# Where the first 4-bit units are unpacked, and the order of the delta layer's gate chain

**Trace summary.** The page is one execution under the profiler, slowest core; times in us unless marked ns, Lnnn a source line. Parts: engine busy times, 40 slices in busy tenths (PEclk is TensorE's granted clock), DMA queues, the critical chain, the costliest instruction groups (busy, mean ns, idle before and its releaser), DMA issues. The chain is left out here.

```text
span 1010.0 us, 12899 instructions; the slowest of 8 cores (996.0 to 1010.0 us)
## 1 busy us (share of the span) xinstructions
PE 819.4 (81%) x4167; PEld 611.0 (60%) x4167; DVE 642.0 (64%) x1404; ACT 487.9 (48%) x974; POOL 297.7 (29%) x362
## 2 busy tenths in 40 slices
PE   3559956688889798897998888998568994889987
PEld 2124423457875577766687666896346883667776
DVE  3989987588645877557776568653336665157631
ACT  4466623665556555556556365543213333225532
POOL 3684510168740457603558017000200000000000
PEclk9779997699999999999999989999788997789998
DMA  6000003003000030000020030000578000200000
GB/s 198 1 0 1 1 1 109 1 1 105 22 1 21 1 105 23 1 21 1 22 85 22 2 91 1 1 1 1 147 286 281 1 1 2 92 1 1 1 2 11
DMA packets 17298, 42.02 MB, mean 42 GB/s; under 512 B 7376, under 2 KB 8688, under 8 KB 15184
## 3 DMA queue, kind: packets, MB, share of 16 engines
q1 hardware_dynamic: 15568, 30.86, 9.6%
q0 software_dynamic: 1664, 10.34, 3.0%
HBM read 36.67 MB, written 0.26 MB: 37 GB/s over the span
## 5 line engine op out<-in xcount | busy, mean ns | idle before, releaser
L1772 DVE SCALAR_TENSOR_TENSOR dr_qkv<-bank,dr_cw,dr_qkv 128x511 f32<-128x511 f32 (+2 forms) x96 | 71.2, 746 | 9.2 <-ACT dr_qkv L1464 6.9
L1653 POOL TENSOR_SCALAR_AFFINE_SELECT dr_L<-dr_L 128x512 f32<-128x512 f32 x16 | 10.1, 634 | 222.6 <-DVE dr_L L1790 222.6
L1194 PE MATMUL bank<-dr_W,dr_X 128*128 128x128 f32 x384 | 53.5, 283 | 23.8 <-DVE dr_W L1820 23.7
L1194 PEld LDWEIGHTS bank<-dr_W,dr_X 128*128 128x128 f32 x384 | 48.1, 192 | 37.7 <-DVE dr_W L1820 34.3
L1526 ACT ACTIVATE dr_X<-bank 128x256 f32<-128x256 f32 x96 | 35.5, 382 | 70.6 <-PE bank L1180 70.6
L1130 PE MATMUL bank<-xn_fm,dr_wq 128*128 128x512 f32 x128 | 63.0, 620 | 2.4 <-DVE dr_A L1803 2.4
L1680 POOL COPY dr_Lc<-dr_L 128x256 f32<-128x256 f32 x96 | 52.9, 597 | 8.7 <-PE bank L1184 8.7
L765 PE MATMUL bank<-e_part,e_w 128*128 128x512 f32 (+1 forms) x200 | 53.6, 414 | 0.8 <-DVE shared L931 0.8
L530 POOL TENSOR_TENSOR ma_dbx<-ma_u,ma_b_row 128x512 f32<-128x512 f32 x32 | 43.6, 1370 | 34.7 <-DVE ma_h L632 34.7
L1332 PE MATMUL bank<-dr_wo,dr_o 128*128 128x256 f32 x128 | 34.7, 418 | 16.5 <-DVE dr_o L1915 16.5
L632 DVE TENSOR_TENSOR_SCAN ma_h<-ma_da,ma_dbx 128x512 f32<-128x512 f32 x32 | 45.8, 1430 | 2.3 <-POOL ma_dbx L530 1.3
(11 more groups left out here) (384 smaller groups left out, 2297.1 us busy)
## 6 DMA issues: line engine op xcount, KB each, us to landing
e_w<-in_e_w POOLq DMA_DIRECT2D x4, 1328.0 KB, 14.7
dr_wq<-in_dr_wq SPq DMA_DIRECT2D x4, 1024.0 KB, 6.8
e_w<-in_e_w POOLq DMA_DIRECT2D x1, 2560.0 KB, 24.0
e_w<-in_e_w SPq DMA_DIRECT2D x1, 2048.0 KB, 11.4
dr_wg<-in_dr_wg SPq DMA_DIRECT2D x4, 512.0 KB, 7.9
dr_wo<-in_dr_wo SPq DMA_DIRECT2D x4, 512.0 KB, 4.2
mla_wo<-in_mla_wo SPq DMA_DIRECT2D x1, 2048.0 KB, 10.5
mla_wqn<-in_mla_wqn SPq DMA_DIRECT2D x1, 1536.0 KB, 9.1
```

The costliest lines, as they stand in the source:

```text
L1194: last = pe.matmul(ps[WB[j]][:, HW + q * P:HW + (q + 1) * P], X[:, j, q, :], W[:, j, of_pair(q)], start=True, stop=True)
L1772: ins = dve.scalar_tensor_tensor(out=qkv[:, i, n:], in0=ps[TILE[i]][:, 0:S - n], scalar=cw[:, i, 3 - n:4 - n], in1=qkv[:, i, n:], op0=ALU. ...
```

**Starting point.**

| what | before |
|---|---|
| timed, median (lowest to highest) | 1015.44 us (1013.32 to 1057.64) |
| the profiled execution's own time; its span | 1011.7 us; 1010.0 us |
| spans of the eight cores | 996.0 to 1010.0 us |
| stretch 0 to 57.8 us (start of the first layer): VectorE, ScalarE, GpSimd busy | 40.45, 31.23, 31.78 us |
| stretch 57.8 to 149 us (scans): VectorE, ScalarE, GpSimd busy | 83.92, 47.13, 41.75 us |
| stretch 149 to 203 us (start of the delta layer): VectorE, ScalarE, GpSimd busy | 34.03, 28.77, 4.67 us |
| granted clock in the three stretches | 0.81, 0.95, 0.66 |

**Task.**

```python
# layer 0
dt = softplus(dt_x @ W_dt.T + b_dt)
h  = exp(dt * A)_t * h + (dt * B * x)_t        # a scan over time, then y = h . C
# layer 1, attention part
beta = sigmoid(x @ w_beta.T)
alpha = exp(-exp(log_A) * softplus(x @ w_alpha.T + dt_bias))
qkv = silu(causal_conv4(x @ w_qkv.T))          # then the delta rule, driven by alpha and beta
# layer 1, MLP part: code -> value
LUT = [0, .5, 1, 1.5, 2, 3, 4, 6, -0, -.5, -1, -1.5, -2, -3, -4, -6]
W = LUT[code] * scale_of_its_block_of_32
```

**Patch.** Units 0 and 1 are still taken and prepared in the first layer, but ScalarE makes two partial tiles of each instead of three, and VectorE combines them in four operations (`whole_unit`); GpSimd makes none there. Units 2 and 3 go to the start of the delta layer: taken by VectorE ahead of its gates, prepared by ScalarE (one after the gates, one between the third and the fourth projection's first tap), combined by GpSimd after the rows of sums. `conv(0)` moves from the middle of the gate chain to its end.

```diff
+def halve_unit(act, v, u):
+    act.wait_ge(nv["sgn"], u + 1)
+    act.activation(v["hi4"][:, u, :], v["m"][:, u, :], ACT.Copy, scale=0.5)
+    act.activation(v["sgn"][:, u, :], v["sg"][:, u, :], ACT.Copy, scale=-0.25, bias=1.0).then_inc(nv["part"], 1)
+def whole_unit(dve, v, u, st):
+    nv, to = v["sig"], v["wgt"][:, 0, u, :]
+    half, sgn = v["hi4"][:, u, :], v["sgn"][:, u, :]
+    dve.wait_ge(nv["part"], u + 1)
+    st.mark(dve.tensor_tensor(sgn, sgn, v["scale"][:, 0, :], ALU.mult))
+    st.link(dve.scalar_tensor_tensor(out=to, in0=half, scalar=2.0, in1=half, op0=ALU.max, op1=ALU.add))
+    st.link(dve.scalar_tensor_tensor(out=to, in0=to, scalar=6.0, in1=to, op0=ALU.max, op1=ALU.add))
+    dve.scalar_tensor_tensor(out=to, in0=to, scalar=8.0, in1=sgn, op0=ALU.subtract, op1=ALU.mult).then_inc(nv["done"], 1)
-EARLY_UNITS = 4
+EARLY_UNITS = 2
...
 # first layer, ScalarE
-                unpack_unit(act, packed, 0, 0)
-                unpack_unit(act, packed, 0, 1)
+                for unit in range(EARLY_UNITS):
+                    halve_unit(act, packed, unit)
...
                 logarithm(1)
-                unpack_unit(act, packed, 0, 2)
                 row_of_b(0)
                 silu(0)
                 row_of_b(1)
-                unpack_unit(act, packed, 0, 3)
...
 # first layer, GpSimd
-                finish_unit(pool, packed, 0, 0)
-                pool.wait_ge(packed["sig"]["done"], 1)
...
-                pool.wait_ge(sig["rest2"], 1)
-                for unit in range(1, EARLY_UNITS):
-                    finish_unit(pool, packed, 0, unit)
...
 # first layer, VectorE
-                take_unit(dve, packed, 0, 0)
-                take_unit(dve, packed, 0, 1)
+                for unit in range(EARLY_UNITS):
+                    take_unit(dve, packed, 0, unit)
+                for unit in range(EARLY_UNITS):
+                    whole_unit(dve, packed, unit, eo)
...
-                take_unit(dve, packed, 0, 2)
                 join(0)
                 hidden(0)
-                take_unit(dve, packed, 0, 3)
                 join(1)
...
 # delta layer, ScalarE
                         gates_and_rates()
+                        unpack_unit(act, packed, 0, EARLY_UNITS)
                         act.wait_ge(sig["cw_in"], 16)
                         tap(0)
                         tap(1)
                         decay_of_start()
                         tap(2)
+                        unpack_unit(act, packed, 0, EARLY_UNITS + 1)
                         tap(3)
...
 # delta layer, GpSimd
+                pool.wait_ge(pre["crow"], 1)
+                for u in range(EARLY_UNITS, NEXT):
+                    finish_unit(pool, packed, 0, u)
...
 # delta layer, VectorE
-                dve.wait_ge(pre["part"], 16 * len(steady))
+                for u in range(EARLY_UNITS, NEXT):
+                    take_unit(dve, packed, 0, u)
...
                         gates()
-                        dve.wait_ge(sig["cw_in"], 16)
-                        conv(0)
                         rates()
                         running_sums()
                         rows_of_sums()
                         decay_of_start()
-                        for i in range(1, QK):
+                        dve.wait_ge(sig["cw_in"], 16)
+                        dve.wait_ge(pre["part"], 16 * len(steady))
+                        for i in range(QK):
                             conv(i)
```

More of the change, by code:

```diff
@@ L249, in finish_unit @@
 def finish_unit(pool, v, turn, u):
-    nv, n, nib, r_ = v["sig"], turn * NV_UNITS + u, u % 2, u % 2
+    n, nib, r_ = turn * NV_UNITS + u, u % 2, u % 2
+    nv, m = v["sig"], n - EARLY_UNITS
     to = (v["wgt"], v["wup"], v["wdn"])[u // 2][:, turn % 2, nib, :]
@@ L254, in finish_unit @@
     pool.tensor_copy(to, v["m"][:, r_, :]).then_inc(nv["mag"], 1)
-    pool.wait_ge(nv["mag"], n + 1)
+    pool.wait_ge(nv["mag"], m + 1)
     pool.wait_ge(nv["part"], n + 1)
     pool.tensor_tensor(to, to, v["hi4"][:, r_, :], ALU.add).then_inc(nv["v1"], 1)
-    pool.wait_ge(nv["v1"], n + 1)
+    pool.wait_ge(nv["v1"], m + 1)
     pool.tensor_tensor(to, to, v["hi6"][:, r_, :], ALU.add).then_inc(nv["v3"], 1)
@@ L261, in finish_unit @@
                        ).then_inc(nv["v2"], 1)
-    pool.wait_ge(nv["v3"], n + 1)
-    pool.wait_ge(nv["v2"], n + 1)
+    pool.wait_ge(nv["v3"], m + 1)
+    pool.wait_ge(nv["v2"], m + 1)
     pool.tensor_tensor(to, to, v["sgn"][:, r_, :], ALU.mult).then_inc(nv["done"], 1)
-EARLY_UNITS = 4
+def halve_unit(act, v, u):
+    nv = v["sig"]
+    act.wait_ge(nv["sgn"], u + 1)
[10 more added lines that the diff above has]
+EARLY_UNITS = 2
 def mamba_and_experts(nc, g, d, E, M, weights, packed):
@@ L998, in delta_rule_and_mlp @@
         mb = lambda n, s, t=F32: ctx.enter_context(nc.sbuf_tensor("nv_" + n, s, t))
+        NEXT = EARLY_UNITS + 2
         wgt, wup, wdn = (packed[n] for n in ("wgt", "wup", "wdn"))
@@ L1579, in beside_first @@
                     def beside_first(s):
-                        if gi == 0 and 1 <= s <= NU - EARLY_UNITS:
-                            unpack_unit(act, packed, 0, EARLY_UNITS + s - 1)
+                        if gi == 0 and 1 <= s <= NU - NEXT:
+                            unpack_unit(act, packed, 0, NEXT + s - 1)
                         if s <= 1:
@@ L1689, in _ @@
                     if gi == 0:
-                        for u in range(EARLY_UNITS, NU):
+                        for u in range(NEXT, NU):
                             finish_unit(pool, packed, 0, u)
@@ L1863, in beside_first @@
                             conv(s + 2)
-                        if gi == 0 and s < NU - EARLY_UNITS:
-                            take_unit(dve, packed, 0, EARLY_UNITS + s)
+                        if gi == 0 and s < NU - NEXT:
+                            take_unit(dve, packed, 0, NEXT + s)
                     def v_tok(c):
```

**Estimate beforehand.** The prediction took VectorE, slowed by GpSimd, to set the first layer's scan start. Gains of 15.3 us less 0.8 gave about 14.5 us, or 1.4%: 1001 us, 8 times in 10 between 994 and 1008.

**Effect.** The kernel now needs 1.5% less time.

The kernel with the change took 998.8 us (median; 995.21 to 1009.21, four executions) beside 1014.38 us (1012.03 to 1057.64) of the kernel before on the same chip. The ratio is 0.9848 with a 95% interval of 0.9823 to 0.9874: faster by 12.8 to 18.0 us. In the longest execution of each kernel (1009.21 and 1057.64 us) some cores had a lower granted clock, and the ratio leaves these two out. The profiled execution took 999.97 us, and its slowest core spanned 998.2 us.

What follows compares the result with a forecast made beforehand.

Steps and rivals of the forecast that it cites:

- VectorE sets the start of the scans, and its operations are slowed by GpSimd: First layer, 21.36 us to first scan at 57.77: VectorE almost without pause, slowed beside GpSimd; scans about 15 us sooner.
- The two prices: VectorE's full-tile SBUF operations in the first layer: 0.68 us while GpSimd rests, 1.64 us while it combines a unit.
- The joins: Two joins of seven VectorE operations, first layer: from 9.1 and 9.2 us to 5.0 each, 8.3 us gained.
- The two series: Two series of four VectorE operations, first layer: from 5.4 and 5.9 us to 2.7 each, 5.9 us gained.
- VectorE's own work for two units in idle time: Ahead of 21.36 us: eight new operations, 5.8 us, nearly all within 7.86 us idle, ending about 0.5 us late.
- Two takings of codes out of the stretch: First layer before the scans: taking two units out of the codes leaves VectorE's stretch, 1.6 us.
- the forecast 15.3 us: Summed gain of the forecast, before 0.8 us is subtracted; the scans were to start about 15 us sooner.
- The delta layer: Layer receiving units 2 and 3 and the moved convolution: forecast cost 0.5 to 1 us.
- ScalarE's second unpacking: Delta layer, ahead of the decays: 2.0 us of new work meets 1.72 us idle, costing about 0.5 us.
- The convolution taken out of the gate chain gains almost nothing: Delta layer: the chain's matmul waits behind four projections, running at 169.86 us whether input is ready at 169.4 or 165.6.
- The named way to no gain: Delta layer: GpSimd's two units slow twelve convolutions by 0.9 us each, 11 us, plus 4 us of ScalarE's unpacking: 1016 us.

**Why the prediction held, and which of its terms did not.**

The main cause of the measured outcome: GpSimd no longer reads SBUF beside VectorE's two logarithm series and joins in the first layer, so VectorE's operations with two SBUF inputs (tiles in the on-chip memory that both engines read) take 0.69 us where they took 1.64, and the scans, which start when VectorE is done, start 13.84 us sooner (57.27 to 43.43 us, medians of the eight cores). Nothing later gives it back: a core's span ends 14.55 us sooner. With GpSimd's combining of units 2 and 3 alone put beside the joins again, and VectorE's and ScalarE's part of it held in place, the scans start 8.65 us later (44.52 to 53.17 us): 7.4 us by slower operations, 1.25 us by waiting for GpSimd's queue. With VectorE's combining of units 0 and 1 given back to GpSimd they start 3.5 us later, although GpSimd is then idle for 9.8 us before its next input. The two parts sum to 13.2 us if the whole move of units 2 and 3 is counted (53.17 less 43.43, 9.7 us).

Point by point:

- "VectorE sets the start of the scans, and its operations are slowed by GpSimd": right. Nine additions on GpSimd that nothing waits for delayed the scans by 6.45 us, with GpSimd idle for 6.04 us or more behind them.
- The two prices, 0.68 us for an operation while GpSimd rests and 1.64 us while it combines: both held, but the row read for the first does not show GpSimd at rest. VectorE's operation at 37.00 us stands beside GpSimd's copy of a unit, which took 1.34 us there and 0.74 elsewhere, and the next operation took 0.98 us. The row that shows the price is the one at 38.73 us, which begins in GpSimd's idle 0.96 us, and the joins with GpSimd's units gone have 0.69 us. In the kernel before:

```profile
36.82 1.34 POOL L254 CAST nv_wup<-nv_m 128x512 f32<-128x512 int32 x1 [4.36 <-DVE nv_m L234]
...
37.72 0.98 DVE L81 TENSOR_TENSOR ma_wz<-ma_lz,ma_wz 128x512 f32<-128x512 f32 x1
...
38.73 0.69 DVE L82 TENSOR_TENSOR ma_wz<-ma_wz,ma_dt 128x512 f32<-128x512 f32 x1
...
39.12 1.43 POOL L257 TENSOR_TENSOR nv_wup<-nv_wup,shared 128x512 f32<-128x512 f32 x1 [0.96 <-ACT shared L246]
```

- The joins, forecast to shrink from 9.1 and 9.2 to 5.0 us each: 5.0 and 5.8 us in the profiled core, 7.5 us gained where 8.3 were forecast. The second meets GpSimd's multiplication for the first scan, which could not start so early before (1.45 us for one operation).
- The two series, forecast to shrink from 5.4 and 5.9 to 2.7 us each: this term was too large. They took 3.9 and 3.1 us. The times before cover five operations each, two with one input and three with two, and the 2.7 us are four times 0.68; undisturbed, the five take 3.06 us. GpSimd's second small subtraction falls on the first series, as it did before (23.93 us): three operations 2.98 us in place of 2.15. Gained 4.3 us where 5.9 were forecast.
- VectorE's own work for two units in idle time, forecast to end 0.5 us late: the first series began 1.2 us later (22.05 against 20.88 us; 20.89 with the units given back to GpSimd). One of the eight operations took 1.52 us beside GpSimd's first subtraction. On four of the eight cores VectorE was done 0.23 us before its input came from ScalarE, so more than its own work set the start there.
- Two takings of codes out of the stretch, forecast 1.6 us: 1.3 us by the step from routing to the first join, which shrank by 0.67 us for one of them.
- Left out of the sum: GpSimd's backlog before, 1.25 us of waiting ahead of the first scan, which is gone, and a small operation between the series that took 0.69 us and takes 0.17. Together: the forecast 15.3 us, less 1.6 (series), 0.8 (joins), 0.7 (late start) and 0.3 (takings), plus 1.25 and 0.5, is 13.7 us; measured were 13.84. So the forecast gain of 14.5 us came near the measured one in part by luck: terms too large by 3.4 us stood against 1.75 us left out and a cost of 0.8 us in the delta layer that did not come.
- The delta layer, forecast to cost 0.5 to 1 us: this step failed, by little. ScalarE's second unpacking was put at 2.0 us against an idle 1.72 us, with about 0.5 us lost. Its three operations overlap and take 1.75 us, and the idle time, which is 1.72 or 1.93 us by core, holds them: the decays follow the start of TensorE's decay rows by 0.43 to 0.65 us, before as after. The stretch to the first triangle took 43.1 us before and 42.6 after; kernels with the same delta layer took 41.3 to 42.8 us, so these 0.5 us are not a gain that is shown.
- The convolution taken out of the gate chain gains almost nothing, as TensorE's projections stand ahead of the chain's matmul: right within 0.5 us. With the convolution put back the kernel took 999.22 us, and the matmul stood 9.12 us behind the first projection (median of the cores), as without it (9.23 us). On cores whose projections were fast the matmul did wait for the chain, 8.92 us at the least, where 8.4 us was the least without the convolution.
- The named way to no gain, that GpSimd slows the twelve convolution operations by 0.9 us each, did not happen: they took 0.75 us each beside it. They read one input from PSUM. The Trainium skill (SBUF — State Buffer, Who interferes with whom) says that a VectorE instruction with at most one SBUF input, outside its two-port modes, does not contend with GpSimd, and by that rule they are not slowed; the 0.75 us agree, as do the 0.69 and 1.64 us of the operations with two.

The forecast of 1001 us and the measured 998.8 us differ by less than the interval of the ratio, 5.2 us wide. What the 1.8 us between the shift of the first scan, 13.84 us, and the difference of the timed medians, 15.6 us, are stays open; the timed interval, 12.8 to 18.0 us, holds both.

**What to carry to other kernels.**

Price an operation of VectorE with the operation of GpSimd beside it, by shape and by where its inputs lie: the same line taking 0.69 us in one place and 1.64 in another shows the cost before any experiment does. Work moved off GpSimd is worth what it does to VectorE's critical stretch, not GpSimd's own busy time; the ten operations of two units cost nothing that could be seen beside convolutions that read PSUM and cost 8.65 us beside joins that read SBUF twice. Before shortening a chain of small operations, look at what stands ahead of its next step in the queue of the engine that takes it over.

**What the runs showed of the hardware that was not expected.**

- A fill on GpSimd, which reads nothing, left VectorE's operations with two SBUF inputs alone (2.14 us for three) but held those with one, down to a 128x4 `tensor_scalar` (1.29 us, 0.17 alone) and a 128x8 copy (1.01 us, 0.17 alone). A 128x2048 fill took 1.91 us.
- Beside a steady row of GpSimd's additions both engines fall into step: VectorE's operations take 1.66 us each in place of 0.69, GpSimd's 1.58 us each (14.25 us over nine) in place of 1.26.
